# Last stage of a fused four-layer block: two buffers for the normalised tile, another order of steps, and the first products and silu of a tile in two halves

### What is the reference?

```python
def act_quant(x):
    scale = 127.0 / jnp.clip(jnp.max(jnp.abs(x), axis=-1, keepdims=True), 1e-05)
    return jnp.clip(jnp.round(x * scale), -128.0, 127.0) / scale
def bitlinear158(x, w, b):
    return jnp.einsum('bsd,od->bso', act_quant(rms_norm(x)), weight_quant(w)) + b
h = jax.nn.silu(bitlinear158(x, w1, b1))       # 512 -> 2048, x is 2048 tokens
h = jax.nn.gelu(h, approximate=False)
h = layer_norm(h, ln_g, ln_b)
return bitlinear158(h, w2, b2)                 # 2048 -> 512
```

### What does the change do?

`y` becomes two buffers, taken by the parity of the pair, and `shift` waits for the transpositions of the pair two before it. In the order, `q2_transpose` of tile 0 goes ahead of `h` of tile 0, `stats` ahead of `mm1` of tile 1, `q2_transpose` of tile 1 ahead of `h` of tile 1; `deq2` becomes an entry of its own at the end. `mm1` fills two banks and signals, then the other two; silu reads two banks at a time (1,024 columns) and signals for each, and each half of the next `mm1` waits for the silu of its own two banks. The loop body holds two rounds where it held one.

```diff
-    y = sb("f_y", [P, 2, INNER])
+    y = [sb(f"f_y{i}", [P, 2, INNER]) for i in range(2)]
...
-        order = [("h", 1, 0), ("mm1", 1, 1), ("q2_transpose", -1, 0), ("stats", 0, 0), ("h", 1, 1), ("q2_transpose", -1, 1),
+        order = [("q2_transpose", -1, 0), ("h", 1, 0), ("stats", 0, 0), ("mm1", 1, 1), ("q2_transpose", -1, 1), ("h", 1, 1),
                  ("mm2", -1, 0), ("shift", 0, 0), ("add", -1, 0), ("mm2", -1, 1), ("gelu", 1, 0), ("quantize_x", 2, 0),
                  ("xq", 2, 0), ("add", -1, 1), ("x_transpose", 2, 0), ("deq1", 2, 0), ("mm1", 2, 0),
-                 ("affine", 0, 0), ("quantize", 0, 0)]
-
-        def full_round(r):
+                 ("affine", 0, 0), ("quantize", 0, 0), ("deq2", 0, 0)]
+
+        def full_round(r, par):
             for what, ahead, t in order:
                 if not isinstance(r, int) or 0 <= r + ahead < PAIRS:
-                    step(what, r + ahead, t)
+                    step(what, r + ahead, t, (par + ahead) % 2)
 
         for r in range(-2, 1):
-            full_round(r)
-        with eng.Fori(0, PAIRS - 3) as i:
-            full_round(i + 1)
-        for r in range(PAIRS - 2, PAIRS + 1):
-            full_round(r)
+            full_round(r, r % 2)
+        with eng.Fori(0, PAIRS // 2 - 2) as i:
+            full_round(i * 2 + 1, 1)
+            full_round(i * 2 + 2, 0)
+        for r in range(PAIRS - 3, PAIRS + 1):
+            full_round(r, r % 2)
...
-                    dve.wait_ge(s["silu_done"], b * 2)
+                    dve.wait_ge(s["silu_done"], b * 4)
...
-                    dve.wait_ge(s["q2T_full"], b * 2)
+                    if not (isinstance(b, int) and b == 0):
+                        dve.wait_ge(s["q2T_full"], b * 2 - 2)
...
-
+                if what == "deq2":
                     dve.wait_ge(s["added"], b * 2)
...
-                    act.wait_ge(s["mm1_full"], n + 1)
-                    nc.scalar.activation(h[:, t, :], ps[:, H_BANK:H_BANK + IBANKS, :].rearrange("p a n -> p (a n)"), ACT.Silu,
-                                         scale=deq1[:, t:t + 1]).then_inc(s["silu_done"], 1)
+                    for c in range(2):
+                        act.wait_ge(s["mm1_full"], n * 2 + c + 1)
+                        nc.scalar.activation(h[:, t, c * 1024:c * 1024 + 1024],
+                                             ps[:, H_BANK + 2 * c:H_BANK + 2 * c + 2, :].rearrange("p a n -> p (a n)"), ACT.Silu,
+                                             scale=deq1[:, t:t + 1]).then_inc(s["silu_done"], 1)
...
-                    pe.wait_ge(s["silu_done"], n)
-                    for c in range(IBANKS):
-                        for k in range(KT):
-                            op = nc.tensor.matmul(ps[:, H_BANK + c, :], xqT[:, t, k, :], w1[:, k, c * 512:c * 512 + 512],
-                                                  start=(k == 0), stop=False)
-                    if t == 0:
-                        pe.wait_ge(s["invT_done"], b + 1)
-                    if isinstance(b, int) and n == 0:
-                        pe.wait_ge(s["b1_spread"], 48)
-                    for c in range(IBANKS):
-                        op = nc.tensor.matmul(ps[:, H_BANK + c, :], invT[:, t, :], b1_rows[:, c * 512:c * 512 + 512],
-                                              start=False, stop=True)
-                    op.then_inc(s["mm1_full"], 1)
+                    for half in range(2):
+                        if not (isinstance(b, int) and n == 0):
+                            pe.wait_ge(s["silu_done"], n * 2 - 1 + half)
+                        for c in (2 * half, 2 * half + 1):
+                            for k in range(KT):
+                                nc.tensor.matmul(ps[:, H_BANK + c, :], xqT[:, t, k, :], w1[:, k, c * 512:c * 512 + 512],
+                                                 start=(k == 0), stop=False)
+                        if t == half == 0:
+                            pe.wait_ge(s["invT_done"], b + 1)
+                        if isinstance(b, int) and n == 0:
+                            pe.wait_ge(s["b1_spread"], 48)
+                        for c in (2 * half, 2 * half + 1):
+                            op = nc.tensor.matmul(ps[:, H_BANK + c, :], invT[:, t, :], b1_rows[:, c * 512:c * 512 + 512],
+                                                  start=False, stop=True)
+                        op.then_inc(s["mm1_full"], 1)
...
```

More of the change, by code:

```diff
@@ L1845, in _, with step @@
                          kept.w_d[half:].rearrange("c p n -> p c n")).then_inc(s["w2_loaded"], 16)
-            def step(what, b, t):
+            def step(what, b, t, par):
                 if what == "add" and t == 1:
@@ L1961, in step @@
                         dve.wait_ge(s["ln_loaded"], 32)
-                    dve.wait_ge(s["q2T_full"], b * 2)
+                    if not (isinstance(b, int) and b == 0):
+                        dve.wait_ge(s["q2T_full"], b * 2 - 2)
                     for i in range(2):
-                        nc.vector.scalar_tensor_tensor(out=y[:, i, :], in0=z[:, i, :], scalar=mv2[:, i, 0:1], in1=ln_g[:, :],
+                        nc.vector.scalar_tensor_tensor(out=y[par][:, i, :], in0=z[:, i, :], scalar=mv2[:, i, 0:1], in1=ln_g[:, :],
                                                        op0=ALU.subtract, op1=ALU.mult).then_inc(s["shifted"], 1)
@@ L1969, in step @@
                         dve.wait_ge(s["shifted"], b * 2 + i + 1)
-                        nc.vector.scalar_tensor_tensor(out=y[:, i, :], in0=y[:, i, :], scalar=rstd2[:, i:i + 1], in1=ln_b[:, :],
+                        nc.vector.scalar_tensor_tensor(out=y[par][:, i, :], in0=y[par][:, i, :], scalar=rstd2[:, i:i + 1], in1=ln_b[:, :],
                                                        op0=ALU.mult, op1=ALU.add).then_inc(s["affine_done"], 1)
@@ L1974, in step @@
                         dve.wait_ge(s["affine_done"], b * 2 + i + 1)
-                        nc.vector.tensor_reduce(amax2[:, i:i + 1], y[:, i, :], AX.X, ALU.max, apply_absolute_value=True
+                        nc.vector.tensor_reduce(amax2[:, i:i + 1], y[par][:, i, :], AX.X, ALU.max, apply_absolute_value=True
                                                 ).then_inc(s["small2"], 1)
@@ L2021, in step @@
                         act.wait_ge(s["shifted"], b * 2 + i - 1 if not isinstance(b, int) or b else 0)
-                        act.wait_ge(s["silu_done"], b * 2 + i + 1)
+                        act.wait_ge(s["silu_done"], b * 4 + 2 * i + 2)
                         nc.scalar.activation(z[:, i, :], h[:, i, :], ACT.Gelu).then_inc(s["gelu_done"], 1)
@@ L2027, in step @@
                         act.wait_ge(s["squared"], b * 2 + i)
-                        nc.scalar.activation(junk[:, :], y[:, i, :], ACT.Square, accum_out=sum_sq[:, i:i + 1]
+                        nc.scalar.activation(junk[:, :], y[par][:, i, :], ACT.Square, accum_out=sum_sq[:, i:i + 1]
                                              ).then_inc(s["squared"], 1)
@@ L2032, in step @@
                     for i in range(2):
-                        nc.scalar.activation(y[:, i, :], y[:, i, :], ACT.Identity, bias=magic[:, :],
+                        nc.scalar.activation(y[par][:, i, :], y[par][:, i, :], ACT.Identity, bias=magic[:, :],
                                              scale=q_scale2[:, i:i + 1]).then_inc(s["rounded2"], 1)
@@ L2085, in step @@
                     for k in range(IT):
-                        op = nc.tensor.transpose(q2T_psum[:, k, :], halves(y[:, t, k * P:k * P + P]), identh[:, :])
+                        op = nc.tensor.transpose(q2T_psum[:, k, :], halves(y[par][:, t, k * P:k * P + P]), identh[:, :])
                     op.then_inc(s["q2T_full"], 1)
```

### Where does the old version spend its time?

How to read it: one execution, slowest core, us unless ns; L and a number is a source line. 1 busy time by engine, 2 the same in 40 slices (tenths; PEclk the granted TensorE clock), 3 DMA queues, 4 the chain that set the end, 5 groups by cost and what they waited for, 6 DMA issues and landing times. The chain is left out here.

```text
span 1929.4 us, 25927 instructions
## 1 busy us (share of the span) xinstructions
PE 1528.5 (79%) x9692; PEld 891.9 (46%) x9692; DVE 957.7 (50%) x1636; ACT 772.6 (40%) x997; POOL 256.0 (13%) x274
## 2 busy tenths in 40 slices
PE   3589888886559999977989999999999745565545
PEld 3444444442548888864435445354453322222222
DVE  2555556552534444424554564555645164666653
ACT  1144444444123443322244344343433346555553
POOL 0000002000042232012112011021110010010000
PEclk8699999998669999998899999999999977878877
DMA  6333333331243464223000010010100110000000
GB/s 189 70 68 72 75 75 71 62 70 58 99 159 136 168 212 152 107 76 141 21 25 28 8 36 12 24 35 1 35 2 1 65 73 0 11 11 22 11 11 22
DMA packets 43627, 121.29 MB, mean 63 GB/s; under 512 B 6881, under 2 KB 11793, under 8 KB 39697
## 3 DMA queue, kind: packets, MB, share of 16 engines
q1 hardware_dynamic: 36098, 100.63, 17.4%
q0 software_dynamic: 5760, 18.88, 3.1%
q10 hardware_dynamic: 1680, 0.49, 0.1%
HBM read 80.24 MB, written 23.07 MB: 54 GB/s over the span
## 5 line engine op out<-in xcount | busy, mean ns | idle before, releaser
L510 DVE TENSOR_REDUCE w_neg_max<-ps 128x2 f32<-128x512 f32 x256 | 173.4, 688 | 117.5 <-PE ps L702 115.5
L610 ACT ACTIVATE w_probs<-ps 128x512 f32<-128x512 f32 (+1 forms) x256 | 131.8, 543 | 149.5 <-PE ps L722 149.5
L990 DVE TENSOR_REDUCE c_neg_max<-ps 128x4 f32<-128x1024 f32 x128 | 155.4, 1223 | 57.8 <-PE ps L1124 57.1
L1062 ACT ACTIVATE c_probs<-ps 128x1024 f32<-128x1024 f32 x128 | 125.0, 1033 | 44.9 <-PE ps L1142 44.8
L2072 PE MATMUL ps<-f_w,f_xqT 128*128 128x512 bf16 x256 | 80.3, 484 | 59.7 <-ACT f_h L2016 59.7
L2092 PE MATMUL ps<-f_w,f_q2T 128*128 128x512 bf16 x256 | 79.6, 481 | 39.9 <-DVE x L1946 39.9
L698 PE MATMUL ps<-w_kT,w_qT 99*64 99x256 bf16 x1024 | 106.4, 289 | 5.7 <-DVE w_neg_max L510 4.4
L1124 PE MATMUL ps<-c_kT,c_qT 48*128 48x256 f32 x512 | 66.1, 349 | 53.8 <-DVE c_neg_max L990 38.1
L702 PE MATMUL ps<-w_mask_q,identb 128*128 128x512 bf16 x256 | 101.4, 396 | 0.0
L719 PE MATMUL ps<-w_qT,w_kT 102*128 102x512 bf16 (+1 forms) x256 | 90.9, 358 | 9.1 <-DVE w_neg_max L510 5.0
L1124 PEld LDWEIGHTS ps<-c_kT,c_qT 48*128 48x128 f32 x512 | 43.5, 210 | 110.1 <-DVE c_neg_max L990 47.7
(11 more groups left out here) (294 smaller groups left out, 3130.9 us busy)
## 6 DMA issues: line engine op xcount, KB each, us to landing
m_wgu<-in_m_wgu SPq DMA_DIRECT2D x8, 1408.0 KB, 6.1
y_d<-m_y SPq DMA_DIRECT2D x8, 1280.0 KB, 6.2
c_qT<-c_q_hi SPq DMA_DIRECT2D x64, 128.0 KB, 4.4
c_w_raw<-in_f_w SPq DMA_DIRECT2D x8, 1024.0 KB, 6.8
m_w_raw<-in_f_w SPq DMA_DIRECT2D x8, 1024.0 KB, 6.1
m_wd<-in_m_wd SPq DMA_DIRECT2D x8, 768.0 KB, 6.8
c_ctxT<-in_ctxT SPq DMA_DIRECT2D x8, 512.0 KB, 3.5
c_qT<-c_q_lo SPq DMA_DIRECT2D x32, 128.0 KB, 4.8
```

Source lines behind the costliest of these rows:

```text
L510: nc.vector.tensor_reduce(neg_max[:, t, h:h + 2], bank(*j).rearrange("p (h k) -> p h k", h=2), AX.X, ALU.max, negate=True).then_inc(done[j ...
L610: nc.scalar.activation(weights(n), src, ACT.Exp).then_inc(done[jobs.slot(j)], 1)
L990: nc.vector.tensor_reduce(neg_max[:, t, :, 2 * ip:2 * ip + 2, gi], banks(*j).rearrange("p r (i k) -> p r i k", i=2), AX.X, ALU.max, negate ...
L1062: nc.scalar.activation(probs[:, n % RING, :, :], banks(*j), ACT.Exp).then_inc(done[jobs.slot(j)], 1)
```

### How fast was the old version?

| | before |
|---|---|
| median of three runs | 1933.14 us (1930.05 to 1934.07) |
| profiled execution, its own time | 1931.24 us |
| its span | 1929.4 us |
| mean granted TensorE clock | 0.898 |
| TensorE (PE) busy | 1528.5 us, 79% |
| VectorE (DVE) busy | 957.7 us, 50% |
| ScalarE (ACT) busy | 772.6 us, 40% |
| GpSimd (POOL) busy | 256.0 us, 13% |

### What happened to the run time?

Faster: a run takes 2.9% less time than it did.

| | before | after |
|---|---|---|
| median | 1933.61 us (4 runs, 1930.05 to 1934.13) | 1873.7 us (4 runs, 1870.97 to 1890.33) |
| ratio to before | | 0.9712, 95% interval 0.9655 to 0.9769 |
| span of the profiled execution | 1929.4 us | 1869.2 us |
| mean granted TensorE clock | 0.898 | 0.901 |

The change made the kernel faster, by about 60 us where the prediction said 46.

The account below looks back on a forecast made before the run. The last stage was taken as a chain through three engines, none full, at 43.78 us a round. Saving 7.2 a round gives 36 over five rounds, plus about 9 and 2: 46 to 47 in sum, so 1887 us, range 1876 to 1902.

Parts of the forecast that it names:

- The shift leaves the chain: Last stage, VectorE: with two buffers, shift and normalisation (about 9 us) move into the 12.60 us idle time ahead of the shift.
- A round of 36.6 us: Last stage: the remaining terms of a round with small gaps sum to 36.6 us, 7.2 less than 43.78.
- first products of tile 1 with their bias: TensorE in a round: about 6.4 us, as the clock rises on the way, as it did before.
- the lower clock in both products: Case of TensorE staying at its low clock in both products: a round about 40 us, time near 1909 us.
- The last part of a round: From the x quantisation's rounding to the next round's rounding: 9.92 us, unchanged, squares still behind the transposition of x on ScalarE.
- Second products without the low clock: TensorE in a round: second products take 3.6 us instead of 5.30 if TensorE, now without a pause, keeps its clock.
- Half a silu, 1.05 us saved in a round: ScalarE in a round's chain: half a silu counted at 1.05 us, an estimate from the whole of 1.97.
- The last two rounds: End of the last stage: the first of the two loses its wait too, about 9 us, the other about 2.
- Table loads at every change of function, the way to a slower kernel: ScalarE: four more 1.3 us loads between copy and silu, products at low clock; round about 45.5, 1944 us; slower 0.02.

### Why was the prediction right in its direction and its mechanism, and too small?

**The main cause.** The kernel became faster by 60 us (1933.6 to 1873.7) first of all because the normalised tile has a second buffer. With that buffer alone the last stage went from 392.4 to 361.7 us and the kernel from 1928.9 to 1895.4. The new order, added to it, brought the stage to 345.5, and the halves brought it to 334.5. Taken back alone out of the finished change, one buffer instead of two costs 44.2 us of the stage, the old order 27.2, and the whole silu 11.1. Order and halves without the second buffer gained 13.7 us, of which 11.6 stood in the fill. So the second buffer is what makes the rounds short. Behind it the order is worth 16 us without the halves and 27 with them. What the order alone does with one buffer was not run; together with the halves it left the rounds as long as they were, within 2 us over all seven.

**The shift leaves the chain: right.** The prediction saw VectorE stand still for 12.60 us in a round ahead of the shift, until the transpositions had freed the only buffer, and said that two buffers move shift and normalisation (9 us) into that hole. After, the sixteen shifts waited 0.0 us, and the chain of waits doesn't touch them. With one buffer and everything else changed the wait was back, at 10.6 to 14.0 us in the five rounds. The second buffer alone, with the old order and the whole silu, took it to 0.0 too.

**A round of 36.6 us: right for the quick rounds, too short on the average.** The prediction summed what is left of a round: rounding, copy, table load, half a silu, first products, transposition, second products, addition and x quantisation. The five rounds took 36.60, 38.68, 36.33, 38.61 and 36.25 us, 37.3 on the average, and gave 33.8 us where 36 were forecast. The term that was mis-sized is the first products of tile 1 with their bias, put at 6.4 us on the ground that the clock rises on the way. In the quick rounds it did: eight products in 3.60 us and the next in 1.90, 6.8 us with the bias. In the other two both halves ran at 1.2 GHz, 3.6 us each, with the granted clock at 0.50 over nine microseconds, and the term was 8.9. The prediction had a case with the lower clock in both products, 40 us a round; here only the first products had it, and the second ones took 3.62 us in all five. The last part of a round, from the rounding of x to the start of the next round, was taken as unchanged at 9.92 us and measured 10.1.

**Second products without the low clock: right.** They were put at 3.6 us, since TensorE would come to them without a pause, and took 3.62 in all five rounds, where those of tile 0 had taken 5.2 to 5.3 in three rounds and 3.62 in two. With the second buffer, the old order and the whole silu TensorE paused 2.15 to 2.21 us between the two transpositions, and the second products of tile 0 took 5.0 to 5.3 us again in four rounds of five. The pause by itself does not decide it, though: before the change it was 2.15 us in all five rounds, and in the two whose first products had taken longest (6.1 us for sixteen) it was followed by full clock, as in this one:

```profile
1764.17 1.05 PE L2086 MATMUL ps<-f_identh,f_y 128*128 128x128 f16 x16 [2.15 <-ACT f_q2T L2039]
1765.06 3.62 PE L2092 MATMUL ps<-f_w,f_q2T 128*128 128x512 bf16 x16
```

Before the change the lower clock cost nothing here either: these products ran beside shift and normalisation, 9 us of VectorE, ahead of the same addition, and the rounds with 3.62 us (44.2 and 44.3) were no shorter than those with 5.2 to 5.3 (43.8 to 44.1). Only when the second buffer has moved those two steps away do the products stand in the chain. The order brought 2.5 us a round behind the second buffer; about half of it is the shorter products (4.9 us on the average to 3.62), the other half that they start about 1.3 us earlier.

**Half a silu, 1.05 us saved in a round: the saving did not show.** A half took 1.11 us and a pair of them 2.12, against 1.97 for the whole. The Trainium skill, page "ScalarE: Activation LUTs", section "What ACT_TABLE_LOAD costs", puts an activation with one operand of one value a partition at about 280 ns plus 0.833 ns an element. An estimate by it is 1.13 us for a half and 1.99 for a whole, and the traces agree (1.11 and 1.97). TensorE did resume about 0.9 us earlier, 8.4 instead of 9.3 us behind the scale of the second quantisation, with which a round is counted to begin, but the rounds were 37.3 us with the halves and 37.6 without: in every second round the clock rose later, which cost 2.3 us and took most of the gain back. In the old order the halves even lengthened the five rounds, from 200.6 to 208.2 us.

**The fill: left out, and the largest miss.** The sum of the prediction had only rounds. Ahead of them the first pairs pass through first products and silu with nothing else for TensorE to do. Before, it ran sixteen products in 5.3 us, the first part of them at the lower clock, and between the two tiles of each of the first two pairs it waited 3.40 us for a table load and the silu of 2,048 columns. In halves it works on two banks while silu reads the other two. The wait of 3.4 us is gone; the products of tile 1 with their bias keep the full clock and take 5.05 us instead of 6.45; and behind them stands half a silu instead of a whole one, 0.9 less. That is about 5.7 us a pair and 11.5 us of fill, 80.8 to 69.4, and without the halves it is back at 80.8. The trace before had the rows for it, ahead of the first round.

**The last two rounds: close.** They were put at 9 and 2 us and gave 8.1 and 4.5. In the last one the shift had waited too and now starts 5.4 us behind the scale instead of 8.2, and the second products of tile 1 ahead of the last addition took 3.61 us instead of 5.30.

**Table loads at every change of function, the way to a slower kernel: did not come.** A round has two table loads of 1.28 us after as before, and silu with the copy between its tiles needs no further one.

**The sum.** Rounds 33.8, last two 12.5, fill 11.5 and the rest 0.2 make 57.9 us in the stage (the terms are rounded), and 2.35 us came from the stages ahead of it, whose code is the same. The forecast of 46 to 47 lacked the 11.5 of the fill. That it hit the rest, 46.4, was partly luck: five rounds overrated by 2.2 us stood against two last ones underrated by 1.5.

What stays open: why the clock rises later in every second round. The rows tell the two kinds apart by what TensorE did ahead: in the quick rounds the first products of the next pair and their bias still ran when the round began, and the transpositions followed at once, up to 3.6 us into the round; in the slow rounds these products were done earlier and TensorE stood idle for 2.3 us before the transpositions. That this is the reason was not tried.

### What carries over to other kernels?

When an engine stands idle for a buffer and the step that waits is followed on the same engine by the head of the chain, a second buffer takes the whole step out of the round; look for this before splitting operations. A new order and finer pieces together can be worth much or little depending on that buffer, so price them in combination, and price the fill and the last rounds each by their own rows, not as a share of a steady round. After the change the round's length is set by the chain of small steps, and each term in it that runs on TensorE has two prices, by the clock that it is granted. A slow step that another engine's work covers costs nothing until that work has been moved away.

### What did the runs show of the hardware?

- The clock took turns with the rounds. In the profiled execution of the changed kernel, in a loop of equal rounds, rounds of 36.3 to 36.6 and 38.6 to 38.7 us alternated, with 0.83 and 0.72 granted over a round. In a slow round the lower clock lasted from the start of the products, 8.4 us behind the scale, to about 16.7, some 8.3 us of nearly unbroken work of TensorE; in a quick round the products were at full clock from 12.7 on.
- Equal pauses were followed by different clocks. Behind a pause of 2.15 us between two transpositions sixteen products took 5.2 to 5.3 us in three rounds of the kernel before and 3.62 in two.
- A finer interleaving of TensorE and ScalarE was no gain by itself: with two buffers in the old order the halves made the granted clock of the profiled stage 0.71 instead of 0.75, and in its five full rounds the transpositions ahead of the pause took 1.89 us in two, where they took 1.07 in all five without the halves.
- The last stage began at 1520.7 to 1536.1 us in profiled executions of kernels that are alike up to it, 15 us apart. The two earliest had a granted clock of 0.94 over their first 380 us, the others 0.90 or 0.91. Differences under about 10 us between such kernels are therefore read from the stage, not from the whole time: the kernels with two buffers in the old order, with and without halves, have equal stages in the profiled executions (361.7 us) and medians of 1898.8 and 1895.4. A stage read from one execution is a single sample too.
